# Attention and mixture-of-experts layer on one core: key copies on ScalarE, routing weights kept by token, new orders

## The chip, the cores and the metric

One core of one Trainium2 chip runs the whole layer as a single program. The metric is the device time of one execution in microseconds (us); the table below gives the median of three runs. A core has five instruction streams that only semaphores tie together: TensorE (PE, matmuls), VectorE (DVE), ScalarE (ACT), GpSimd (POOL) and SyncE (SP, which here only issues DMAs). PEld is TensorE's weight load.

## What is computed

Eight sequences of 128 tokens and 256 columns go through two residual blocks. The first is an mLSTM-style attention with 16 heads of 16 columns; the second is a mixture of 8 experts of which every token uses its 2 best, beside a shared feed-forward part.

```python
x = x + xattn(layernorm(x), ctx, ctx)     # D = exp(log_D - max), C = qk*D, h = C @ v / normalizer, head norm
x = x + ffn(layernorm(x))
# in ffn:
top_p, top_i = top_k(softmax(x @ gate_w.T), 2)
combine = zeros((n, E)).at[arange(n)[:, None], top_i].set(top_p)
out_e = einsum('enf,ecf->enc', silu(h1) * h2, expert_proj)
y = einsum('ne,enc->nc', combine, out_e) + sigmoid(x @ shared_gate_w.T) * shared
```

## The kernel before

Every engine's program is written by hand as small steps (functions), and a table per engine (`PE_AT`, `ACT_AT`, `DVE_AT`, `POOL_AT`, `SP_AT`) gives each instance of a step a number, its tick. The loop `for t in range(END)` of an engine emits the steps whose tick is `t`; steps with the same tick come in the order of that loop's body. So the ticks set nothing but the order of instructions on each engine. Waits on semaphores do the rest, and an engine that waits holds all that stands behind it.

The work falls into stages that run into one another:

- **Head.** Rows of x are normed, transposed to queries (`q_columns`, `qk_columns`), and the gates of a set of sequences (`SETS`: 2, 4 and 2 of them) give running maxima (`gate_rows`), which SP writes to DRAM and reads back, spread over all partitions, into four buffers `Z` (`maxima_out`, `maxima_in`). Beside them the keys of each sequence are copied twice, each copy with the heads of one parity zeroed (`key_parities`, on POOL, one 128x512 instruction per sequence), so that 32-row matmuls see one head. `centred_values` on POOL prepares the values.
- **Attention.** 16 units (sequence b, half u; n = 2b+u). Each goes POOL `mask` (L495), ACT `decays` (8 exponentials, L626), PE `scores` (L1161, 16 matmuls), DVE `scores` (L864, twice), PE `outputs` (L1177). The scores of unit n+1 wait for DVE to have read those of unit n; `Z` of unit n+4 waits for `outputs` of unit n.
- **Heads.** Per sequence: PE `output_columns`, ACT `heads`, DVE `norms` and `head_variances`, then the inverse square root of 16 variances: for the first `EARLY` = 2 sequences on ACT by a logarithm and an exponential (`scales`), for the others on POOL by a power (L505 in `scaled_heads`). POOL multiplies (L506, L510), DVE adds and norms again, ACT and DVE split the row into two fp16 parts in `xrow` (`high_rows` L673, `low_rows` L904).
- **Shared part and routing.** For each group g of 2 sequences, 6 chunks: PE `shared_up` (L1243), ACT tanh, DVE `features` (L1003, L1006), PE `shared_down` (L1257), DVE `shared_out` (L1014). Routing: `route`, `ranks`, `route_part2`, `places` on DVE give each token its two slots in a DRAM table `xs` that is sorted by expert. `row_weights` on POOL (L478 to L488) puts the token's number and its two weights beside the row in `xrow` (width `XW` = 258), and `rows_out` scatters the rows by four indirect DMAs per group (L526). POOL also makes the low parts of the expert weights (`low_weights`, L468, 8 pieces). `xs` is filled beforehand by ten DMAs of about 0.9 MB (`fill`). The greatest weight of each table is found in pieces on DVE (L797), spread by a matmul (L1145) and turned into scales (L805 to L813).
- **Experts.** 23 tiles of 128 rows: SP fetches a tile of `xs` (`xg`), PE transposes it (L1266), multiplies (L1284), transposes the features (L1295, L1296), multiplies again (L1306). DVE multiplies the result by the row's weight (`expert_out`, L1035) and POOL scatters it to `ys` (L533).
- **Last stage.** SP reads both contributions of each sequence, POOL adds them (`pairs`, L540), DVE adds the rest (L1041), SP stores.

`kT` and `xg` share memory, as do the expert buffers and `w_ex`, so some tiles carry the other's name in the profile.

## Time and profile before

| | |
|---|---|
| median of 3 runs | 242.24 us (239.94 to 243.57) |
| the profiled execution | 240.4 us |
| its span, first to last instruction | 238.6 us |
| busy share of the span | PE 75%, DVE 68%, POOL 60%, ACT 54% |
| mean granted TensorE clock | 0.81 of full |
| head, to the first mask | 0 to 27 us |
| attention, with heads and the first of the shared part | 27 to 119 us |
| rest of the shared part, routing and scatter | 119 to 162 us |
| experts | 162 to 222 us |
| last stage | 222 to 238.6 us |

A busy share says little here, since the stages differ in what ends last. The rows are read in three ways: windows show how full each engine is in a stretch; the chain of waits follows the end of the program back from releaser to releaser; the timeline of one engine shows its gaps and what ended them. The span's time plus 1.8 us is the time of that execution.

### The profile page before, as it was taken

How to read it: one execution, taken by the hardware profiler on the slowest of the kernel's cores; microseconds unless marked ns; L12 is line 12 of the kernel's file. 1: busy time of each engine (PE TensorE's matmuls, PEld its weight loads, DVE VectorE, ACT ScalarE, POOL GpSimd, SP SyncE). 2: the span in 40 equal slices, each digit the busy share in tenths (PEclk: the TensorE clock that was granted, in tenths of full speed). 3: DMA queues.
4: the chain of work that ended last, by engine and by line, in shares of the span. 5: the costliest groups of instructions: out<-in, count | busy, mean ns of one | idle time of the engine just before them, and what ended most of it. 6: DMA issues, size and time to landing. Idle time of an engine off the chain costs nothing.

```text
span 238.6 us, 4917 instructions
## 1 busy us (share of the span) xinstructions
PE 179.9 (75%) x1505; PEld 139.3 (58%) x1505; DVE 162.3 (68%) x413; ACT 129.1 (54%) x352; POOL 143.0 (60%) x197
## 2 busy tenths in 40 slices
PE   0867589679569596699899959886999999997000
PEld 0635457457457475487587838764687888885000
DVE  2789686998575999969998798872345545543034
ACT  2132397797866899788697304212465565552000
POOL 6889951320786898689678987740034444444264
PEclk9976655555555779799999988998899999999755
DMA  6999974699999879820001000223433333110295
GB/s 204 356 280 351 404 298 173 207 281 252 257 315 280 236 270 278 318 91 0 3 0 65 29 0 22 69 90 86 115 110 113 113 95 112 45 68 22 62 282 184
DMA packets 28409, 38.98 MB, mean 163 GB/s; under 512 B 3036, under 2 KB 21344, under 8 KB 28384
## 3 DMA queue, kind: packets, MB, share of 16 engines
q1 hardware_dynamic: 25504, 33.60, 45.5%
q0 software_dynamic: 1872, 4.22, 5.1%
q10 hardware_dynamic: 1008, 0.85, 1.3%
q8 instruction: 13, 0.21, 0.4%
q14 instruction: 12, 0.10, 0.1%
HBM read 24.68 MB, written 14.89 MB: 166 GB/s over the span
## 4 chain that ended last, share of the span: by engine, by line
PE 36%; DVE 22%; POOL 21%; issue 8%; DMA 7%; ACT 3%; SPq 1%; ACTq 1%; DVEq 0%; POOLq 0%
PE pQ L1284 9%; PE pM L1306 8%; PE pQ L1161 7%; DVE Z L864 6%; POOL xs L526 5%; POOL kT L446 3%; PE pT L1266 2%; POOL hst L505 2%; DMA Z<-ys 2%; PE pO L1177 2%; ACT Z L626 2%; DMA bias_sb<-bias_g 2%; PE pU L1243 2%; DVE x_sb L888 2%; POOL rstd L441 1%
## 5 line engine op out<-in xcount | busy, mean ns | idle before, releaser
L533 POOL DMA_INDIRECT ys<-w_ex,kT x23 | 22.6, 983 | 41.8 <-DVE w_ex L1035 41.8
L626 ACT ACTIVATE Z<-Z,a_tm 128x128 f32<-128x128 f32 x128 | 39.3, 388 | 5.6 <-POOL Z L495 5.6
L1243 PE MATMUL pU<-x2T,up 128*128 128x256 f16 x264 | 34.6, 289 | 9.7 <-DVE w_up L1006 9.7
L1243 PEld LDWEIGHTS pU<-x2T,up 128*128 128x128 f16 x264 | 26.2, 103 | 16.4 <-DVE w_up L1006 7.0
L1161 PE MATMUL pQ<-q_sb,kT 32*128 32x128 f32 x256 | 28.3, 384 | 9.3 <-DVE Z L864 9.3
L1161 PEld LDWEIGHTS pQ<-q_sb,kT 32*128 32x128 f32 x256 | 24.3, 277 | 14.5 <-issue 8.5
L495 POOL TENSOR_SCALAR_AFFINE_SELECT Z<-Z 128x1024 f32<-128x1024 f32 x16 | 17.9, 1120 | 16.3 <-DMA Z<-m_rows 16.3
L864 DVE SCALAR_TENSOR_TENSOR Z<-pQ,Z 128x512 f32<-128x512 f32 x32 | 20.5, 683 | 9.3 <-PE pQ L1161 6.0
L1024 DVE SCALAR_TENSOR_TENSOR w_ex<-w_ex,pQ 128x176 f32<-128x176 f32 x23 | 7.8, 338 | 26.8 <-ACT w_ex L717 26.8
L1284 PE MATMUL pQ<-ex,w_ex 128*128 x138 | 25.3, 321 | 0.8 <-issue 0.8
L1257 PE MATMUL pD<-w_dn,w_up 128*128 128x256 f32 (+1 forms) x96 | 25.5, 399 | 0.0
L1306 PE MATMUL pM<-wd_ex,w_ex 128*128 x92 | 23.9, 382 | 1.3 <-DVE w_ex L1035 0.7
L735 ACT ACTIVATE w_up<-pU,unscale 128x256 f32<-128x256 f32 (+1 forms) x24 | 11.1, 469 | 16.6 <-PE pU L1243 15.6
L526 POOL DMA_INDIRECT xs<-xrow,slot x16 | 16.3, 1016 | 4.9 <-issue 4.1
L1257 PEld LDWEIGHTS pD<-w_dn,w_up 128*128 128x128 f32 (+1 forms) x96 | 17.2, 195 | 3.2 <-issue 1.3
L1306 PEld LDWEIGHTS pM<-wd_ex,w_ex 128*128 128x128 f32 x92 | 16.4, 190 | 4.2 <-issue 2.0
L505 POOL TENSOR_TENSOR hst<-hst,half 128x16 f32<-128x16 f32 x6 | 17.6, 2930 | 1.0 <-DVE hst L883 1.0
L724 ACT ACTIVATE w_ex<-pO 128x256 f32<-128x256 f32 x23 | 8.8, 384 | 15.9 <-PE pO L1296 15.8
L1284 PEld LDWEIGHTS pQ<-ex,w_ex 128*128 128x128 f16 x138 | 12.9, 100 | 6.3 <-issue 1.2
L709 ACT ACTIVATE w_ex<-pT 128x512 f16<-128x512 f16 x23 | 13.6, 593 | 5.2 <-PE pT L1266 5.2
L1177 PE MATMUL pO<-Z,va 128*32 128x128 f32 x256 | 15.1, 377 | 1.5 <-DVE Z L864 1.5
L717 ACT ACTIVATE w_ex<-pQ,unscale 128x176 f32<-128x176 f32 x23 | 9.4, 407 | 8.1 <-PE pQ L1284 8.1
(172 smaller groups left out, 376.9 us busy)
## 6 DMA issues: line engine op xcount, KB each, us to landing
Z<-m_rows SPq DMA_DIRECT2D x16, 512.0 KB, 5.4
xs<-pad SPq DMA_DIRECT2D x5, 903.0 KB, 8.9
xs<-pad SPq DMA_DIRECT2D x5, 774.0 KB, 8.6
kT<-xs SPq DMA_DIRECT2D x23, 129.0 KB, 2.1
w_ex<-up_ex SPq DMA_DIRECT2D x4, 704.0 KB, 7.7
wd_ex<-down_ex SPq DMA_DIRECT2D x4, 512.0 KB, 8.9
Z<-ys SPq DMA_DIRECT2D x8, 256.0 KB, 5.0
x_sb<-x SPq DMA_DIRECT2D x8, 128.0 KB, 4.3
```

The costliest lines, as they stand in the source:

```text
L495: pool.affine_select(out=z, in_=z, compare_op=ALU.is_ge, fill=FAR, base=0, pattern=[[0, UH], [1, S]], channel_multiplier=-1).then_inc(z_ok, 1)
L505: link(pool.tensor_tensor(hst[:, r, 4, :], hst[:, r, 3, :], half[:, :], ALU.pow))
L526: pool.indirect_dma_start(out=xs[:, :], out_offset=bass.IndirectOffsetOnAxis(ap=slot[:, b, c:c + 1], axis=0), in_=xrow[:, b % (2 * GB), c, ...
L533: pool.indirect_dma_start(out=ys[:, :], out_offset=bass.IndirectOffsetOnAxis(ap=to, axis=0), in_=y_ex[:, j % YR, :], in_offset=None, bound ...
L626: last = act.activation(Z[:, n % ZB, i, :], Z[:, n % ZB, i, :], ACT.Exp, bias=a_tm[:, h:h + 1], scale=-1.0)
L864: dve.scalar_tensor_tensor(out=z[:, k], in0=pQ[k][:, :].rearrange("p (c i) -> p c i", c=2), scalar=DH ** -0.5, in1=z[:, k], op0=ALU.mult, ...
L1161: last = pe.matmul(pQ[k][:, i * S:(i + 1) * S], kT[j:j + 32, b, e, c, :], q_sb[j:j + 32, b, c, :], start=True, stop=True)
L1177: last = pe.matmul(pO[32 * g:32 * g + 32, (2 * c + u) * S:(2 * c + u + 1) * S], va[:, b, at:at + 32], Z[:, n % ZB, i, :], start=True, stop ...
L1243: last = pe.matmul(pU[n % 2][:, w * TOK:(w + 1) * TOK], up16[:, c, a, w, kk, :], x2T[:, g % 2, part_x, kk, :], start=(kk == 0 and i == 0), ...
L1257: last = pe.matmul(pD[:, b * E:(b + 1) * E], h_ff[f2, n % 4, b * S:(b + 1) * S], w_dn[f2, c, :], start=(b == 0 and c == 0), stop=(c == NC_ ...
L1284: last = pe.matmul(pQ[j % 2][:, 0:2 * FM], xT[:, j % 2, 2 * part_x + kk, :], w.rearrange("p w e f -> p w (e f)"), start=(kk == 0 and i == ...
L1306: last = pe.matmul(pM[:, 0:E], hT[:, j % 2, i, :], w[:, i, :], start=(i == 0), stop=(i == 1))
```

## The change

1. `key_parities` goes from POOL (one 128x512 instruction per sequence) to ACT (two 128x256 copies per sequence with a scale per partition).
2. The two routing weights of a token no longer travel with its row. `row_weights` writes them to a tile `share` in token order, and `rows_out` waits for the slots and copies the token number itself; `XW` is 257. `expert_out` copies instead of multiplying. In the last stage POOL's `pairs` is gone; DVE's `final_out` does two multiply-adds.
3. `EARLY` is 4: the inverse roots of four sequences are made on ACT.
4. In the expert loop `value_load` (the register with the tile's expert) stands before the tile's transpose instead of between transpose and multiply.
5. All tables of ticks are new.

```diff
-XW = E + 2
+XW = E + 1
...
-EARLY = 2
+EARLY = 4
...
+SP_AT = dict(up=[52, 58, 73, 86], ex=[64, 77, 214, 223], mrow=[76, 122, 283], Z=[89, 96, 103, 147, 154, 172, 191,
...
-            def key_parities(b):
-
-                pool.wait_ge(in_k[b], 16)
-                pool.tensor_tensor(kT[:, b].rearrange("p e c s -> p e (c s)"),
-                                   k_sb[:, b].rearrange("p c s -> p (c s)").unsqueeze(1).to_broadcast([P, 2, E]),
-                                   par.unsqueeze(2).to_broadcast([P, 2, E]), ALU.mult).then_inc(kT_ok, 1)
...
                 pool.wait_ge(slot_ok, g + 1)
-                if g >= 2:
-                    pool.wait_ge(xs_in[g - 2], 2 * GB * 16)
-                pool.tensor_copy(xrow[:, q0:q0 + GB, :, E].bitcast(I32), tok[:, b0:b0 + GB, :])
...
-                    last = pool.tensor_tensor(xrow[:, q0:q0 + GB, c, E + 1], part[:, :, 0], part[:, :, 1], ALU.add)
+                    last = pool.tensor_tensor(share[:, b0:b0 + GB, c], part[:, :, 0], part[:, :, 1], ALU.add)
...
-                pool.wait_ge(weight_ok, g + 1)
+                b0, q0 = GB * g, GB * (g % 2)
+                if g >= 2:
+                    pool.wait_ge(xs_in[g - 2], 2 * GB * 16)
+                pool.wait_ge(slot_ok, g + 1)
+                pool.tensor_copy(xrow[:, q0:q0 + GB, :, E].bitcast(I32), tok[:, b0:b0 + GB, :]).then_inc(tok_ok, 1)
+                pool.wait_ge(tok_ok, g + 1)
...
-            def pairs(b):
-
-                pool.wait_ge(yt_in[b], 16)
-                pool.tensor_tensor(yt[:, b, 0], yt[:, b, 0], yt[:, b, 1], ALU.add).then_inc(pair_ok, 1)
...
+            def key_parities(b):
+
+                if b == 0:
+                    act.wait_ge(in_const, 16)
+                act.wait_ge(in_k[b], 16)
+                for e in range(2):
+                    last = act.activation(kT[:, b, e].rearrange("p c s -> p (c s)"), k_sb[:, b].rearrange("p c s -> p (c s)"),
+                                          ACT.Copy, scale=par[:, e:e + 1])
+                last.then_inc(kT_ok, 1)
...
-                dve.tensor_scalar(y_ex[:, j % YR, :], pM[:, 0:E], xg[:, j % XR, E + 1:E + 2], None,
-                                  ALU.mult).then_inc(ey_ok, 1)
+                dve.tensor_copy(y_ex[:, j % YR, :], pM[:, 0:E]).then_inc(ey_ok, 1)
...
-                dve.wait_ge(pair_ok, b + 1)
+                if b == 0:
+                    dve.wait_ge(weight_ok, NG)
+                dve.wait_ge(yt_in[b], 16)
                 dve.wait_ge(y_ok, b + 1)
-                dve.tensor_tensor(o_sb[:, b, :], y_sb[:, b, :], yt[:, b, 0], ALU.add).then_inc(o_ok, 1)
+                dve.scalar_tensor_tensor(out=y_sb[:, b, :], in0=yt[:, b, 0], scalar=share[:, b, 0:1], in1=y_sb[:, b, :],
+                                         op0=ALU.mult, op1=ALU.add).then_inc(added, 1)
+                dve.wait_ge(added, b + 1)
+                dve.scalar_tensor_tensor(out=o_sb[:, b, :], in0=yt[:, b, 1], scalar=share[:, b, 1:2], in1=y_sb[:, b, :],
+                                         op0=ALU.mult, op1=ALU.add).then_inc(o_ok, 1)
...
+                experts[j] = pe.value_load(expert_of[0:1, j:j + 1], min_val=0, max_val=NEX - 1)
                 free(T_BEFORE, ("xt", j))
```

**POOL ahead of the last two scatters.** This is the order on POOL from the low weights (`ex`) before group 2's scatter to that scatter (`xs<-xrow,slot`), before the change:

```order
L468 TENSOR_TENSOR ex<-w_ex,ex 128x704 x2
L515 TENSOR_SCALAR ve<-mv 128x1
L516 TENSOR_TENSOR rstd<-ve,half 128x1
L468 TENSOR_TENSOR ex<-w_ex,ex 128x704
L478 COPY xrow<-tok 128x4
L479 TENSOR_TENSOR place<-place 128x16
L480 TENSOR_TENSOR place<-place 128x16
L482 TENSOR_TENSOR place<-place 128x2x4 x2
L485 TENSOR_TENSOR place<-place 128x2x2 x2
L488 TENSOR_TENSOR xrow<-place 128x2 x2
L526 DMA xs<-xrow,slot 8320x258 x4
```

And the same place of the changed kernel, to the scatter of group 3:

```order
L460 TENSOR_TENSOR ex<-w_ex,ex 128x704
L504 TENSOR_SCALAR ve<-mv 128x1
L505 TENSOR_TENSOR rstd<-ve,half 128x1
L460 TENSOR_TENSOR ex<-w_ex,ex 128x704 x3
L515 COPY xrow<-tok 128x4
L520 DMA xs<-xrow,slot 8320x257 x4
L460 TENSOR_TENSOR ex<-w_ex,ex 128x704
L515 COPY xrow<-tok 128x4
L520 DMA xs<-xrow,slot 8320x257 x4
```

The weights (`place`) of groups 2 and 3 no longer stand ahead of a scatter; they follow the last one. Three pieces of `ex` stand between the last `rstd` and group 2's scatter, and one more between the scatters.

**DVE at the scales of the expert weights.** `wpow<-pM` reads what PE's matmul spread; `hst<-xn` and what follows are a head's variances, `x_sb<-x_sb,ht` the addition to the row. Before (the next row, left out, is the scores of unit 7):

```order
L805 TENSOR_REDUCE wpow<-pM 128x1
L806 TENSOR_SCALAR wpow<-wpow 128x1
L807 TENSOR_SCALAR wpow<-wpow 128x1
L809 RECIPROCAL wpow<-wpow 128x1
L810 TENSOR_SCALAR unscale<-wpow 128x1
L811 TENSOR_SCALAR unscale<-unscale 128x1
L813 TENSOR_SCALAR wmul<-wpow 128x1
L881 TENSOR_REDUCE hst<-xn 128x16
L883 SCALAR_TENSOR_TENSOR hst<-hst 128x16
L888 TENSOR_TENSOR x_sb<-x_sb,ht 128x256
L889 BN_STATS st<-x_sb 128x6
L890 BN_AGGR mv<-st 128x2
```

In the changed kernel (`Z<-pQ,Z` here are the scores of units 8 and 9):

```order
L794 TENSOR_REDUCE wmax<-w_ex 128x1
L797 TENSOR_REDUCE wmax<-wmax 128x1
L861 SCALAR_TENSOR_TENSOR Z<-pQ,Z 128x2x256 x2
L802 TENSOR_REDUCE wpow<-pM 128x1
L803 TENSOR_SCALAR wpow<-wpow 128x1
L804 TENSOR_SCALAR wpow<-wpow 128x1
L806 RECIPROCAL wpow<-wpow 128x1
L807 TENSOR_SCALAR unscale<-wpow 128x1
L808 TENSOR_SCALAR unscale<-unscale 128x1
L810 TENSOR_SCALAR wmul<-wpow 128x1
L872 TENSOR_TENSOR hst<-habs,eM 128x16
L861 SCALAR_TENSOR_TENSOR Z<-pQ,Z 128x2x256 x2
```

The scales stood between the scores of units 6 and 7, with a variance and a row's addition behind them. Now they stand behind the scores of unit 8, and only one small `hst<-habs,eM` lies between them and the scores of unit 9.

**PE at the start of the experts.** `pD` is the shared part's second product, `pU` its first, `pT<-cst` the transposes of a fetched tile. Before:

```order
L1257 MATMUL pD<-w_dn,w_up 128x256 x4
L1243 MATMUL pU<-x2T,up 128x256 x18
L1257 MATMUL pD<-w_dn,w_up 128x256 x8
L1266 MATMUL pT<-cst,kT 128x128 x8
L1277 TENSOR_LOAD w_ex
L1277 ISA x2
L1284 ISA
L1284 MATMUL pQ<-ex,w_ex 128x352
```

In the changed kernel:

```order
L1259 MATMUL pD<-w_dn,w_up 128x256 x2
L1245 MATMUL pU<-x2T,up 128x256 x12
L1269 TENSOR_LOAD w_ex
L1269 ISA x2
L1273 MATMUL pT<-cst,kT 128x128 x4
L1245 MATMUL pU<-x2T,up 128x256 x12
L1269 TENSOR_LOAD w_ex
L1269 ISA x2
L1273 MATMUL pT<-cst,kT 128x128 x4
L1287 ISA
L1287 MATMUL pQ<-ex,w_ex 128x352
```

The second products of the last group's six chunks are gone from here: two of them stand between the matmuls of the last three experts, and four behind the last. Two of its first products stand among the first transposes.

**SP and the first units.** Before, SP issued in this order: `w_dn`, the first piece of `up`, the write of the first maxima, `up`, the first piece of `ex`, unit 0, `up`, units 1 and 2, `up`, unit 3. Now it is `up` twice, `ex`, `up`, the write of the maxima, `ex`, `up`, units 0 to 2, a fill, the write of the second maxima, two fills, unit 3. `w_dn` stands between units 6 and 7, and of the ten fills seven (six before) stand ahead of unit 11.

## Rows read from the trace of the kernel before

**Rows 1.** Windows of the span: us, then busy us of each engine, granted clock, DMA share, GB/s.

```profile
27.00:52.00 25.00, 19.86 (x184) 15.26 (x184) 19.64 (x35) 20.71 (x65) 9.52 (x12) 0.50 0.76 252
52.00:82.00 30.00, 21.93 (x212) 16.75 (x212) 22.34 (x54) 22.89 (x76) 18.87 (x21) 0.56 1.01 283
...
121.00:162.00 41.00, 36.06 (x268) 29.34 (x267) 34.01 (x108) 16.53 (x43) 31.13 (x43) 0.96 0.12 40
```

**Rows 2.** Chain of waits that ended last: start us, us, engine, tile, line.

```profile
121.62 2.92 POOL hst L505
...
132.56 2.90 POOL hst L505
...
137.21 3.13 POOL ex L468 x2
...
151.43 0.20 POOL xrow L478
...
157.65 2.89 DMA xs<-xrow,slot
...
162.18 2.13 DMA kT<-xs
...
164.44 0.40 PE pT L1266 x4
...
190.90 0.90 PE pQ L1284 x6
...
193.10 0.90 PE pQ L1284 x6
```

**Rows 3.** VectorE's timeline: start us, us, line, operation, tiles, count, idle before it.

```profile
41.64 1.29 DVE L864 SCALAR_TENSOR_TENSOR Z<-pQ,Z 128x512 f32<-128x512 f32 x2 [0.83 <-PE pQ L1161]
...
49.19 1.29 DVE L864 SCALAR_TENSOR_TENSOR Z<-pQ,Z 128x512 f32<-128x512 f32 x2 [0.55 <-ACT Z L626]
...
57.45 1.29 DVE L864 SCALAR_TENSOR_TENSOR Z<-pQ,Z 128x512 f32<-128x512 f32 x2 [0.87 <-PE pQ L1161]
...
63.03 0.29 DVE L805 TENSOR_REDUCE wpow<-pM 128x1 f32<-128x128 f32 x1 [2.29 <-PE pM L1145]
...
65.99 1.27 DVE L864 SCALAR_TENSOR_TENSOR Z<-pQ,Z 128x512 f32<-128x512 f32 x2
...
84.45 0.42 DVE L888 TENSOR_TENSOR x_sb<-x_sb,ht 128x256 f32<-128x256 f32 x1
...
112.67 1.66 DVE L888 TENSOR_TENSOR x_sb<-x_sb,ht 128x256 f32<-128x256 f32 x1
```

**Rows 4.** Groups by line and form: count, busy us, mean ns, idle us before, releaser.

```profile
L526 POOL DMA_INDIRECT xs<-xrow,slot x16 | 16.3, 1016 | 4.9 <-issue 4.1 <-POOL xrow L488 0.7
...
L468 POOL TENSOR_TENSOR ex<-w_ex,ex 128x704 f16<-128x704 f32 x8 | 12.4, 1566 | 0.0
...
L446 POOL TENSOR_TENSOR kT<-k_sb,cst 128x512 f32<-128x512 f32 x8 | 8.3, 1055 | 0.0
...
L600 ACT ACTIVATE q_sb<-pU 128x256 f32<-128x256 f32 x8 | 2.9, 381 | 3.2 <-PE pU L1113 3.1
```

**Rows 5.** GpSimd's timeline, same columns as rows 3.

```profile
26.89 2.14 POOL L495 TENSOR_SCALAR_AFFINE_SELECT Z<-Z 128x1024 f32<-128x1024 f32 x2
...
117.46 0.19 POOL L478 COPY xrow<-tok 128x4 int32<-128x4 int32 x1 [1.75 <-DVE slot L969]
...
119.51 0.52 POOL L515 TENSOR_SCALAR ve<-mv 128x1 f32<-128x1 f32 x1
```

**Rows 6.** TensorE's timeline before and at the first experts, same columns.

```profile
160.74 2.73 PE L1257 MATMUL pD<-w_dn,w_up 128*128 128x256 f32 x11
...
166.61 1.94 PE L1284 MATMUL pQ<-ex,w_ex 128*128 x6 [0.49 <-issue]
```

**Rows 7.** Timeline of the last stage, same columns.

```profile
231.78 3.30 POOL L540 TENSOR_TENSOR Z<-Z 128x256 f32<-128x256 f32 x4 [0.63 <-DMA Z<-ys]
...
233.57 2.13 DVE L1041 TENSOR_TENSOR ctx_sb<-x_sb,Z 128x256 f32<-128x256 f32 x3 [0.61 <-POOL Z L540]
```

108 lines of the change are left out of this document (52 added, 56 removed).

## Prediction

> **What bounds the kernel now.** I read the windows first, then the chain of waits, then VectorE's timeline in the attention. The windows show three different limits. From 27 to 82 us no engine is full: of 55 us PE is busy 42, DVE 42, ACT 44, and the DMA share goes from 0.76 to 1.01 [rows 1]. From 121 to 162 PE is busy 36 of 41 us, DVE 34 and POOL 31 [rows 1]. The reader is to see that a busy share doesn't tell the bound in either place.
>
> The chain does. From 121.62 us it lies on POOL, nearly without a break, until the last scatter has landed, SP has fetched the first tile and PE transposes it at 164.44 [rows 2]. Then PE sets the pace: one expert tile from 190.90 to 193.10, that is 2.20 us, which its own matmuls fill [rows 2].
>
> In the attention the scores on DVE give the pitch: unit 3 at 41.64, unit 4 at 49.19, unit 6 at 57.45, unit 7 at 65.99 [rows 3]. From unit 4 to unit 6 it is 4.13 us a unit. The steps to unit 4 (7.55) and to unit 7 (8.54) are 3.4 and 4.4 longer. In the second DVE stands 2.29 us at the first of the scales, for PE's spreading matmul [rows 3], and behind them it still does a variance and a row's addition before the scores that all units wait for.
>
> **The change, part by part.** The sum is made against the profiled execution, 240.4 us (span 238.6); the median of the three runs is 1.8 higher.
>
> *Key copies.* POOL loses 8 instructions of 1.055 us, 8.4 in all; ACT gains 16 of about the size of its 128x256 copy, 0.381, so 6.1 [rows 4]. On ACT the query copy of sequence 1 now stands behind the key copies of sequences 2 to 4, and the gates of the first set wait for it, with DVE's maxima and SP's write behind them. On POOL the first mask came straight after the value centring, at 26.89, with no idle time ahead of it [rows 5]; now POOL is free early and the mask starts when unit 0 lands. Early transfers: `w_dn` no longer stands ahead of unit 0, but two more weight pieces do. I take 0 for the head, between -1 and +3.
>
> *Attention.* The order takes the wait at the scales away: they stand behind the scores of unit 8, and the matmul they wait for is followed on PE by other work. I count the whole 4.4 for it. Of the 3.4 at unit 4 I count 1.0, since there the scores waited for ACT's exponentials [rows 3], whose place among ACT's other steps has changed, and such a wait may come back elsewhere; the later start of unit 1, behind two readings of expert weights on DVE, costs 0.4. Sum -5.0, between 0 and -10 (both stalls and a smaller pitch).
>
> *Two more head norms on ACT.* POOL loses two powers of 2.9 us, the length of each [rows 2], in the attention, where POOL is busy 28 of 55 us [rows 1]: 0 on the path, and the pair of short ACT instructions per head is hidden likewise. The logarithms still stand ahead of the first tanh, so no table switch is added.
>
> *From the slots of group 1 to the first tile.* Before: POOL starts on them at 117.46 [rows 5] and the first transposes are at 164.44 [rows 2], 46.98 us. What leaves this stretch: the weights of groups 2 and 3, each 2.05 from the copy to the next step (117.46 to 119.51) less the copy itself, 0.19 [rows 5], together 3.7; one `rstd` that now stands ahead, with the wait behind it, until 121.62, 2.1 less [rows 2, 5]; and one wait of about 1 for slots, of the kind of the 1.75 at 117.46 [rows 5]. What enters: three more pieces of low weights, 1.566 each [rows 4], 4.7. Sum -2.1. The price of the new tiny copy and its wait is counted in what stayed. The cover: the slots of group 3 were there when POOL came to them at 151.43, 14.2 after sequence 7's head was done at 137.21 [rows 2]. In the new order POOL has, after that head, two `rstd`, four pieces of low weights, a scatter of 5.3 (21.2 us for four scatters [rows 4]) and another piece, 15 in all, so the slots are ready with under 1 us to spare. If they are later, all of it is on the path.
>
> *PE must follow.* Its shared work ended at 163.47 (160.74 plus 2.73), only 0.97 ahead of the first transposes [rows 2, 6]. With the tile 7 us earlier that would be the bound. Six chunks of second products leave: 11 of those instructions took 2.73, so a chunk of four is 0.99 and six are 6.0 [rows 6]. With 4.9 idle in that window [rows 1] PE can be some 10 us earlier. Two first products now lie between the first transposes, in gaps that PE had anyway.
>
> *Expert loop.* PE waited 0.49 for its sequencer ahead of the first multiply [rows 6]; the register load now stands ahead of the transposes: -0.5. Inside the loop PE is full, so neither the load nor the cheaper DVE copy changes 2.20. Two chunks among the last tiles fall into PE's gaps there: +0.3. The four others run beside the last scatter.
>
> *Last stage.* Before, the last four pairs take POOL 3.30 from 231.78, and DVE's last additions run to 235.70 [rows 7]. Now DVE does two multiply-adds per sequence, which the trace has not in this form; the bounds are its additions, 0.42 alone [rows 3] and 0.71 beside POOL [rows 7]. The Trainium skill, SBUF — State Buffer, section "SBUF: two separate sides", says that a DVE instruction with two SBUF inputs and a GpSimd instruction that reads SBUF lock each other out for the whole instruction; the trace agrees, 0.71 against 0.42. By the rule the new pairs run at the uncontended length. Eight of them for the last four sequences, with some 0.05 between them, take from 231.78 to 235.5 at 0.42 each and to 237.9 at 0.71. POOL is idle there, so I take 0.46, to 235.8: +0.1.
>
> Sum: 0 - 5.0 - 2.1 - 0.5 + 0.3 + 0.1 = -7.2, so 233.2 for an execution like the profiled one. As the median of before lies 1.8 above it, I give 234.0 for the median.
>
> **The rivals.**
>
> *A. As summed*: 234, chance 0.42, own range 230 to 237.
>
> *B. The attention ends as late as before*, because another wait takes the stall's place; DVE, ACT and PE were each busy over three quarters of that time and the order has many places for one. Then -2.2 is left: 238.5, chance 0.23. For it: the step to unit 4, a wait for ACT, was as long as the one to unit 7. Against: the wait that is taken away has its own row.
>
> *C. The order closes more gaps*, also those behind unit 11, up to the -10 above: 229, chance 0.13.
>
> *D. The low weights block DVE.* The addition to a row took 1.66 at 112.67 and 0.42 at 84.45 [rows 3]; the long one lay beside POOL's low weights, which read SBUF. Four pieces now stand close to the last sequence's additions and norm. Three instructions held for 1.24 each are 3.7, of which under 1 is covered: 233.2 + 2.8 = 236, 236.5 with the median. Chance 0.12. The page on SBUF named above has the same rule, and it speaks against this place of the low weights.
>
> *E. The DMA queues become the bound of the attention; slower.* From 52 to 82 their share is 1.01 at 283 GB/s [rows 1]. A fill of 0.9 MB is 3.2 us of that, a unit's load of 0.5 MB 1.9. Two more fills ahead of unit 3 are 6 us after the early start is used up, and one fill per unit from 8 to 12 makes 5.1 a unit against 4.13, 5 more. With 2.2 gained later: 240.4 + 11 - 2.2 = 249. It decides when unit 3 lands later than ACT is ready for it, that is when its scores come after about 46 us. Against it: share 0.76 from 27 to 52 [rows 1], room for 6 us of transfers. Chance 0.10.
>
> **How the numbers follow.** The forecast is A. The range runs from C's centre to behind B: 228 to 240.5; it leaves out E, and a tail of C. Within 2% of 242.24 is 237.4 to 247.1, about what this kernel's runs can tell from no change. Faster: A but for its edge (0.39), C (0.13), most of D (0.10), a third of B (0.08): 0.70. Same: the rest of these and a little of E, 0.21. Slower: 0.09.
>
> **What would show it.** Right: scores of unit 7 before 62 us and of unit 11 before 79; no wait of over 1 us at the scales; slots of group 1 at 113 or earlier; POOL without idle time from there to the last scatter, first transposes near 157; 2.20 a tile; DVE's last instruction about 12 us after the last scatter to `ys`. Wrong: a wait of POOL for slots between the last two scatters (D, or my thin cover), masks that wait for `m_rows` through units 3 to 12 (E), PE working on the shared part when the first tile has landed (then PE, not POOL, is the bound), or half a clock past 90 us.

## The result and the profile after

The changed kernel takes 238.48 us (median of 20 runs, 235.92 to 241.16) against 241.74 (20 runs) for the one before: ratio 0.987, 95% interval 0.984 to 0.990. The forecast was 234.0. So the sign was right and the size was not: 3.3 us came, not the 7.2 of the sum. In the comparisons below, executions that took over 1.5% longer than the fastest of the same kernel are left out of the ratio, so it can differ from the quotient of the medians.

The profiled execution has a span of 236.6 us (before 238.6). Its windows, as in [rows 1], and one more from 100 to 116 us (before: PE busy 15.59 at clock 0.98):

```profile
27.00:52.00 25.00, 19.04 (x186) 14.61 (x185) 21.68 (x40) 20.73 (x65) 6.98 (x6) 0.57 1.05 288
52.00:82.00 30.00, 26.13 (x248) 19.95 (x250) 23.14 (x55) 25.74 (x87) 16.09 (x23) 0.50 1.03 312
100.00:116.00 16.00, 13.60 (x112) 10.67 (x113) 12.52 (x36) 10.32 (x23) 9.20 (x10) 0.86 0.05 17
121.00:162.00 41.00, 32.77 (x229) 25.38 (x228) 36.62 (x101) 16.94 (x42) 33.38 (x44) 0.92 0.10 37
```

From 121 to 162 VectorE is now busy 36.6 of 41 us, and was 34.0. The timeline of VectorE, same columns as [rows 3]:

```profile
44.83 1.27 DVE L861 SCALAR_TENSOR_TENSOR Z<-pQ,Z 128x512 f32<-128x512 f32 x2
48.40 1.29 DVE L861 SCALAR_TENSOR_TENSOR Z<-pQ,Z 128x512 f32<-128x512 f32 x2
...
57.52 1.29 DVE L861 SCALAR_TENSOR_TENSOR Z<-pQ,Z 128x512 f32<-128x512 f32 x2
61.58 1.27 DVE L861 SCALAR_TENSOR_TENSOR Z<-pQ,Z 128x512 f32<-128x512 f32 x2
...
92.39 1.29 DVE L861 SCALAR_TENSOR_TENSOR Z<-pQ,Z 128x512 f32<-128x512 f32 x2 [1.68 <-ACT Z L621]
...
137.77 1.52 DVE L894 TENSOR_SCALAR x<-x_sb,mv,rstd 128x256 f32<-128x256 f32 x1
139.41 3.74 DVE L901 SCALAR_TENSOR_TENSOR xrow<-x,xrow 128x512 f16<-128x512 f32 x2
...
149.02 2.22 DVE L947 SCALAR_TENSOR_TENSOR rank<-rank,ex 128x16 f32<-128x16 f32 x1
```

Unit 7 starts at 61.58, 4.4 us earlier than in [rows 3], as forecast. But at the end of the list there are instructions of 1.5 to 3.7 us that take 0.4 (L894), 1.3 for two (L901) and 0.17 (L947) alone. What lies beside them stands in the timeline of GpSimd, as in [rows 5]:

```profile
41.11 1.09 POOL L484 TENSOR_SCALAR_AFFINE_SELECT Z<-Z 128x1024 f32<-128x1024 f32 x1 [10.56 <-DMA Z<-m_rows]
...
137.63 4.97 POOL L460 TENSOR_TENSOR ex<-w_ex,ex 128x704 f16<-128x704 f32 x3
143.99 0.19 POOL L515 COPY xrow<-tok 128x4 int32<-128x4 int32 x1 [1.39 <-DVE slot L966]
...
149.67 1.53 POOL L460 TENSOR_TENSOR ex<-w_ex,ex 128x704 f16<-128x704 f32 x1
152.61 0.19 POOL L515 COPY xrow<-tok 128x4 int32<-128x4 int32 x1 [1.41 <-DVE slot L966]
```

POOL makes low weights (`ex`) at 137.63 and 149.67, and then stands idle 1.39 and 1.41 us for the slots that VectorE, held beside it, finished late. That is the sign that the prediction named for rival D. The end of the chain of waits, as in [rows 2]:

```profile
157.24 3.93 DMA xs<-xrow,slot
162.80 2.14 DMA kT<-xs
...
221.27 2.08 DMA ys<-w_ex,kT
```

Set out by the prediction's terms, from the two profiled executions (slots: when VectorE's last instruction on them ended; loop: to the last scatter to `ys`):

| stretch | before | after | difference | forecast |
|---|---|---|---|---|
| start to the slots of group 1 | 117.40 | 115.90 | -1.5 | -5.0 |
| slots of group 1 to first transposes | 47.04 | 49.17 | +2.1 | -2.1 |
| first transposes to first multiply | 2.17 | 1.76 | -0.4 | -0.5 |
| loop | 55.41 | 54.44 | -1.0 | +0.3 |
| last scatter to the end | 16.58 | 15.33 | -1.25 | +0.1 |
| sum | | | -2.0 | -7.2 |

At the first transposes the changed kernel is still 0.6 us behind; all that was gained lies after them, where hardly anything was forecast. The questions are where the attention's 5 us went, and what the stretch behind it lost. One part of that loss stands in the rows above: the last scatter to `xs` landed 3.93 us after its issue, and 2.89 before [rows 2].

### The profile page after: what moved, and what is told of

Its sections match the earlier page's. It is cut to its first block, busy times and chain, and to the rows that moved or that the text cites. A ratio compares the mean times of both kernels' runs of the same rounds, so it can differ in the third digit from the quotient of the medians.

```text
span 236.6 us, 4927 instructions
## 1 busy us (share of the span) xinstructions
PE 184.6 (78%) x1505; PEld 144.3 (61%) x1505; DVE 167.1 (71%) x421; ACT 135.3 (57%) x372; POOL 121.7 (51%) x179
## 4 chain that ended last, share of the span: by engine, by line
PE 45%; DVE 20%; DMA 17%; issue 6%; ACT 4%; POOL 3%; SPq 2%; POOLq 0%; DVEq 0%; ACTq 0%
PE pQ L1287 9%; PE pM L1309 8%; PE pU L1245 8%; PE pQ L1163 7%; DMA Z<-m_rows 5%; PE pO L1179 3%; DMA w_up<-up 3%; DVE Z L861 3%; DMA m_rows<-Mrow 3%; PE pT L1273 2%; DMA Z<-ys 2%; PE pD L1259 2%; DMA xs<-xrow,slot 2%; DVE xrow L901 2%; PE pT L1130 2%
## 5 line engine op out<-in xcount | busy, mean ns | idle before, releaser
L1245 PE MATMUL pU<-x2T,up 128*128 128x256 f16 x264 | 37.5, 304 | 7.8 <-DVE w_up L1003 7.6
L1245 PEld LDWEIGHTS pU<-x2T,up 128*128 128x128 f16 x264 | 27.9, 109 | 16.6 <-issue 7.7
L1163 PE MATMUL pQ<-q_sb,kT 32*128 32x128 f32 x256 | 31.2, 414 | 8.5 <-DVE Z L861 8.5
L1163 PEld LDWEIGHTS pQ<-q_sb,kT 32*128 32x128 f32 x256 | 26.8, 304 | 13.5 <-DVE Z L861 7.0
L1287 PE MATMUL pQ<-ex,w_ex 128*128 x138 | 24.4, 313 | 0.0
L1259 PEld LDWEIGHTS pD<-w_dn,w_up 128*128 128x128 f32 (+1 forms) x96 | 17.7, 198 | 4.2 <-DVE x_sb L1011 1.2
L719 ACT ACTIVATE w_ex<-pO 128x256 f32<-128x256 f32 x23 | 8.8, 384 | 15.8 <-PE pO L1299 15.8
L1179 PE MATMUL pO<-Z,va 128*32 128x128 f32 x256 | 15.6, 386 | 0.0
L494 POOL TENSOR_TENSOR hst<-hst,half 128x16 f32<-128x16 f32 x4 | 11.9, 2968 | 4.1 <-DVE hst L880 4.1
L1000 DVE SCALAR_TENSOR_TENSOR w_up<-w_up,pU 128x256 f32<-128x256 f32 (+1 forms) x24 | 9.9, 414 | 5.1 <-ACT w_up L730 4.8
```

The source lines that it names most:

```text
L1163: last = pe.matmul(pQ[k][:, i * S:(i + 1) * S], kT[j:j + 32, b, e, c, :], q_sb[j:j + 32, b, c, :], start=True, stop=True)
L1179: last = pe.matmul(pO[32 * g:32 * g + 32, (2 * c + u) * S:(2 * c + u + 1) * S], va[:, b, at:at + 32], Z[:, n % ZB, i, :], start=True, stop ...
L1245: last = pe.matmul(pU[n % 2][:, w * TOK:(w + 1) * TOK], up16[:, c, a, w, kk, :], x2T[:, g % 2, part_x, kk, :], start=(kk == 0 and i == 0), ...
L1259: last = pe.matmul(pD[:, b * E:(b + 1) * E], h_ff[f2, n % 4, b * S:(b + 1) * S], w_dn[f2, c, :], start=(b == 0 and c == 0), stop=(c == NC_ ...
L1287: last = pe.matmul(pQ[j % 2][:, 0:2 * FM], xT[:, j % 2, 2 * part_x + kk, :], w.rearrange("p w e f -> p w (e f)"), start=(kk == 0 and i == ...
```

## Experiments

### Where the low weights stand

**e1_low_last.** Theory "lock" (rival D) against "VectorE's own work".

```diff
-elo=[422, 428, 487, 515, 525, 532, 538, 566]
+elo=[422, 428, 487, 515, 580, 583, 586, 589]   # rows_out 3 at 573
```

> The changed kernel with one move: POOL makes the last four pieces of the low expert weights (4 to 7) behind the last scatter to xs instead of ahead of it, so that no 128x704 subtraction of POOL lies beside VectorE's work for groups 2 and 3. In the changed kernel the slots of group 2 were written at 143.86, those of group 3 at 152.48 (POOL stood idle 1.39 and 1.41 us for them), and the first transposes ran at 165.07. Theory 'lock': VectorE is held by POOL's reads; then its waits of 1.2 to 2 us beside the pieces go, the slots of group 3 come 3 us earlier or more (149 or before), the first transposes too (162), and the time falls from 238.5 to about 235.5. Theory 'VectorE's own work': from 100 to 162 VectorE is busy 54 of 62 us, and what it does, not what holds it, sets the slots; then the slots of group 3 move by less than 1 us (151.5 to 152.5), POOL only idles longer ahead of them, and the time stays within 1 us of 238.5. In both the four pieces (6.3 us) end before the first multiply of the expert loop needs them.

245.8 us, ratio 1.022 (1.015 to 1.028): slower than either kernel. Timelines of POOL and VectorE:

```profile
149.59 0.19 POOL L515 COPY xrow<-tok 128x4 int32<-128x4 int32 x1 [1.19 <-DVE slot L966]
...
155.15 5.92 POOL L460 TENSOR_TENSOR ex<-w_ex,ex 128x704 f16<-128x704 f32 x4
...
161.11 0.23 DVE L973 TENSOR_TENSOR w_ex<-pM,num 128x64 f32<-128x64 f32 x1 [9.95 <-POOL ex L460]
```

The slots of group 3 are ready 3.0 us earlier (149.46 instead of 152.48) and the last scatter is issued by 155.12 instead of 158.21. So the lock theory holds where it was to be tested. What I had overlooked: `tables`, which tells SyncE what to fetch, builds its lists in the memory of `w_ex` and therefore waits for POOL's last piece, 9.95 us.

**e5_lists_apart.** The same with the lists elsewhere.

```diff
+at, spare = 0, k_sb[:, :].rearrange("p b c s -> p (b c s)")
 owns, at = carve(at, 2, NEX, NEX), at + 2 * NEX * NEX
...
 def tables():
-    dve.wait_ge(elo_ok, NEX)
```

(The wait goes to the first `expert_features`.)

> The changed kernel with the last four pieces of the low expert weights behind the last scatter, as in the run before it, but now the lists of tiles and experts (the step tables on VectorE) are built in the memory of the keys, which is free by then, instead of in that of w_ex, so that they need not wait for POOL's last piece. That run showed the last scatter issued at 155.12 instead of 158.21 and then 9.95 us of VectorE waiting for POOL at the lists. If the pieces' place was worth what it seemed, SyncE now fetches the first tile 3 us earlier: first transposes near 162 instead of 165.07, and 235.5 instead of 238.5. Theory 'PE next': PE is busy 16.5 of 20 us between 146 and 166 with the shared part, so it cannot start the loop 3 us earlier; then the transposes come early but the loop's pace is held back by the shared work between them, the last tile's product (219.65) moves by under 1.5 us, and the time is 237 to 238.

235.6 us, ratio 0.974 (0.965 to 0.982), against 0.987 of the changed kernel. Timelines of POOL and PE:

```profile
147.92 0.19 POOL L516 COPY xrow<-tok 128x4 int32<-128x4 int32 x1 [1.18 <-DVE slot L967]
...
153.52 5.94 POOL L461 TENSOR_TENSOR ex<-w_ex,ex 128x704 f16<-128x704 f32 x4
...
160.61 0.38 PE L1274 MATMUL pT<-cst,kT 128*128 128x128 f16 x4 [1.58 <-DMA kT<-xs]
```

From the slots of group 1 (115.27) to the transposes it is now 45.3 us instead of 49.2; the prediction's sum for this stretch was 44.9. PE followed. Groups of VectorE by form (count, busy, mean ns) of the changed kernel from 116 to 152:

```profile
L901 DVE SCALAR_TENSOR_TENSOR xrow<-x,xrow 128x512 f16<-128x512 f32 x4 | 5.0, 1295 | 0.1
L894 DVE TENSOR_SCALAR x<-x_sb,mv,rstd 128x256 f32<-128x256 f32 x3 | 2.9, 957 | 0.0
L947 DVE SCALAR_TENSOR_TENSOR rank<-rank,ex 128x16 f32<-128x16 f32 x2 | 2.4, 1198 | 0.1
```

and of e5_lists_apart from 115 to 148:

```profile
L902 DVE SCALAR_TENSOR_TENSOR xrow<-x,xrow 128x512 f16<-128x512 f32 x4 | 2.6, 687 | 1.4 <-ACT xrow L669 1.4
L895 DVE TENSOR_SCALAR x<-x_sb,mv,rstd 128x256 f32<-128x256 f32 x3 | 1.8, 583 | 0.0
...
L948 DVE SCALAR_TENSOR_TENSOR rank<-rank,ex 128x16 f32<-128x16 f32 x2 | 0.3, 174 | 0.1
```

Same instructions, 10.3 us of them against 4.7.

**e9_six_last.** Pieces 2 and 3 as well (`elo=[422, 428, 578, 579, 580, 583, 586, 589]`).

> The kernel with the lists apart (235.6), and two more pieces of the low expert weights (2 and 3) behind the last scatter, six in all. If POOL's pieces hold VectorE wherever they stand, the instructions beside pieces 2 and 3 (1.50, 0.77 and 0.71 for rank comparisons that take 0.29 alone, between 126 and 131 us) come down by some 2 us, the slots of group 3 come near 146 instead of 147.79, and the time falls by 1 to 2 us, to 234. Against it: six pieces are 9 to 9.5 us of POOL, so the last ends that long after the last scatter is issued, and ScalarE's first copy of the expert loop waits for it; the first transposes follow the scatter after 7.1 us. So the loop may start only 9.5 us after the scatter: then 2 us are lost at the loop and the time is 235.5 to 236.5.

233.5 us, ratio 0.960 (0.946 to 0.973): the lowest median of all here, 4% under the kernel before. The times alone don't tell it from e5_lists_apart, whose interval overlaps; the traces do, by slots that come 2.5 us earlier. Slots of group 3 at 145.25, last scatter issued by 150.96, first transposes at 158.38; POOL's six pieces ended at 159.9, and the first multiply came 2.5 us behind the transposes (1.75 in e5_lists_apart), which is the price named.

**e16_pieces_early.** The last two pieces too are moved from beside VectorE's routing work, to an earlier place.

```diff
-elo=[422, 428, ...], whi=[..., 402, 420, ...]
+elo=[336, 350, ...], whi=[..., 330, 349, ...]
```

> The kernel with six pieces of low weights last (233.5; 232.2 at its profiled speed), and the other two pieces early: ScalarE's copies for them ahead of unit 13's and 14's exponentials, POOL's subtractions ahead of the masks of units 14 and 15. In all runs of the new order VectorE's instructions between unit 14 and the slots of group 1 are 3.3 us longer than alone, beside these two pieces. If that is their price, it goes (1.5 to 2 us, since VectorE also waits there) and the time falls to 231.5; but ScalarE's two copies (about 1 us each) now stand ahead of exponentials in a stretch where VectorE waits for ScalarE: if that is dearer, unit 13 and 14 come 1 to 2 us later and the time stays at 233 to 235.

234.1 us, ratio 0.963 (0.955 to 0.970): no gain. VectorE's instructions between unit 14 and the slots of group 1 are 1.0 us longer than alone instead of 3.3, but it stands idle 3.5 us instead of 1.9. The slots of group 1 come at 116.2 (115.6).

**e14_before_lists_apart.** Does the kernel before carry the same loss? Its pieces 5 to 7 (`elo=[..., 580, 583, 586]`) go last, the lists go apart.

> The kernel before with the lists in the memory of the keys and the low weights 5 to 7 behind the last scatter: the edit that took 3 us off the changed kernel. If the lock is a loss that both kernels carry, 3 us come off here too, near 238.5. If it was brought in by the new order, which moved pieces 3 to 6 beside the additions and norms of the last sequence, VectorE is hardly freed here (between the slots of group 1 and 3 its instructions are 2.8 us longer than alone before, 8.5 in the changed kernel, 3.0 in the one with the lists apart); what is left is POOL's own 4.7 us on the chain ahead of the last two scatters, of which the slots of group 3 (151.07, POOL came to them at 151.43) let at most 0.5 to 1.5 through: 240 to 241.

239.6 us, ratio 0.977 (0.968 to 0.986), more than I expected. Last scatter issued by 155.58 instead of 158.62. So the old order paid some 2.5 us of this loss as well. From the slots of group 1 to the last scatter it is 41.2 us before, 42.3 after; without the pieces 38.7 and 38.2. So the pieces cost 4.1 us in the new order and 2.5 in the old. Of the difference between the two kernels they explain 1.6 us; the rest of what they cost had been there all along, unseen, since it looked like work.

### Is the attention on the path?

**e6_delay_unit7, e7_delay_group2.** Ten idle copies on VectorE, in one kernel ahead of unit 7's scores, in the other ahead of sequence 6's part.

```diff
+if t == 253:      # e7: 500
+    for _ in range(10):
+        link(dve.tensor_copy(idle[:, 1, :], idle[:, 0, :]))
```

> The changed kernel with ten copies of 128x256 on VectorE, some 3 to 4 us that do nothing, straight ahead of the scores of unit 7. It puts back a delay of the size that the change took away there. If the attention is on the path that sets the end, as the prediction had it, all of it comes out at the end: slots of group 1 at 119.5 instead of 115.9, time 242. If the gain of the attention is lost behind it anyway, because the work behind unit 14 is the bound, the delay is swallowed: unit 12 is later by 3 to 4 us, the slots of group 1 by under 1.5, the time by under 1.5 (238.5 to 240).

> The same ten idle copies on VectorE, but ahead of sequence 6's part of group 2's and 3's work (tick 500, near 134 us). Theory 'VectorE bounds the stretch from 100 to 162': all of the delay (3 to 4 us) comes out at the last scatter (161.5 instead of 158.2) and at the end, 242. Theory 'POOL bounds it', as the prediction's sum had it: POOL's waits for slots were 1.4 each, so it comes out as well but for nothing that POOL could hide. If less than half comes out, PE or the landing of the scatter is the bound there.

The copies of e7_delay_group2, by tile (min, median and max ns; first and last start):

```profile
L1067 DVE COPY idle<-idle x10: 293/294/766, 131.9 to 135.7; 128x256 f32<-128x256 f32 x10
```

Some 4 us in each. e6_delay_unit7: 242.8 us, ratio 1.004 (0.999 to 1.009); against 0.987 that is 1.7%, 4.0 us (2.5 to 5.5 by the intervals). e7_delay_group2: 243.4 us, ratio 1.009 (1.004 to 1.014), 5 us; the last scatter is issued by 162.59, 4.4 later. A delay at either place comes out at the end, in full as far as the intervals tell. So the attention is on the path, and "given back because something else is the bound" falls. That a delay costs doesn't say what an earlier unit gains; the next run is on that.

**e4_scales_later.** Only the move to which the prediction gave the 4.4 us, made in the kernel before (`wscales=[149, 260]`, was 229).

> The kernel before with one move on VectorE: the scales of the expert weights stand behind the scores of unit 8 instead of ahead of those of unit 7 (tick 229 to 260). Both theories expect the scores of unit 7 near 61.6 instead of 65.99, since the wait of 2.29 us for PE's spreading matmul and what stands behind it goes. The prediction's step says that the attention is on the path and these 4.4 us come off the time: 241.7 to 237.5. Theory 'given back': the units behind it wait for their masks (the loads of the maxima share the queues with the fills) or VectorE has the same work left, so that the scores of unit 12 (98.48), the slots of group 1 (117.4) and the first transposes (164.4) move by under 1.5 us: 240.5 to 242.

243.8 us, ratio 1.003 (0.993 to 1.013). Timelines of POOL and VectorE:

```profile
63.31 0.72 POOL L510 TENSOR_TENSOR ht<-ht,lnsc 128x256 f32<-128x256 f32 x1
...
64.07 1.29 DVE L888 TENSOR_TENSOR x_sb<-x_sb,ht 128x256 f32<-128x256 f32 x1 [2.76 <-POOL ht L510]
...
65.95 1.27 DVE L864 SCALAR_TENSOR_TENSOR Z<-pQ,Z 128x512 f32<-128x512 f32 x2
```

Both theories miss: unit 7 starts at 65.95 (before 65.99). With the wait for PE gone, the addition to the row waits 2.76 us for POOL's head, which stands behind a mask that waits for its load. The 2.29 in [rows 3] covered a second wait of the same length.

**e2_unit3_first.** `Z=[89, 96, 103, 104, ...]`, was 147: unit 3's load ahead of the fills.

> The changed kernel with one move: SP issues the load of unit 3's maxima right behind that of unit 2, ahead of the first three fills of xs (in the changed kernel it stood behind them and landed at 41.0, and its mask waited 10.6 us). Theory 'queues': the order of the DMAs sets the pitch of the attention; then unit 3's scores come near 42 instead of 44.8, and those of the units up to 12 some 2 to 3 us earlier than 92.4. Whether this shows in the time: theory 'the attention is on the path' says 2 to 3 us less, about 236; theory 'VectorE's own work behind it' says that the slots of group 1 (115.9) and the first transposes (165.1) move by under 1 us and the time stays at 238 to 239. Theory 'no queue': unit 3 is not earlier than 44 because PE or ACT is late in any case, nothing moves.

240.2 us, ratio 0.993 (0.982 to 1.004), the same as the changed kernel within what it tells. The mask of unit 3 ran at 31.14 instead of 41.11, and its scores at 45.04 instead of 44.83: "no queue" is right. In the changed kernel masks wait for their loads 36 us in 13 waits (before 16 us in 5), and at unit 3 it cost nothing. That holds for unit 3 alone. The changed kernel's chain of waits does run through loads of maxima further on, here ahead of unit 11, and no run moved those:

```profile
66.55 6.08 DMA m_rows<-Mrow
...
72.64 4.81 DMA Z<-m_rows
...
77.59 1.09 POOL Z L484
...
79.95 1.29 DVE Z L861 x2
```

**e10_tanh_later.** In e5_lists_apart the first tanh goes behind unit 14's exponentials (`tanh=[374, ...]`, was 355).

> The kernel with the lists apart, and ScalarE's first tanh, with the table load ahead of it, behind the exponentials of units 12 to 14 instead of ahead of those of unit 12. In the changed kernel VectorE waited 1.68 us for ScalarE ahead of unit 12's scores (92.39) and PE 3.33 for VectorE, and PE's clock was at half for a part of 98 to 121. Theory 'this wait was one of the places where the gain went': unit 12 comes 1 to 2 us earlier, the slots of group 1 too, the time falls by 1 to 2 us, to 234. Theory 'taken in by other idle time': the first features come later and the slots of group 1 stay where they are (115.3), the time stays at 235.6, within 0.8.

236.0 us, ratio 0.979 (0.969 to 0.988). Unit 12 at 92.52 instead of 94.49, slots of group 1 at 115.60 instead of 115.27: taken in by other idle time.

### What the parts are worth

**e11_parity_on_pool** (part 1 undone in e5_lists_apart) and **e12_early_2** (part 3 undone).

```diff
+POOL_AT parity=[27, 34, 42, 46, 64, 68, 72, 77]    # e11; gone from ACT_AT
...
-EARLY = 4                                          # e12
+EARLY = 2
```

> The kernel with the lists apart, part 1 of the change undone: the key copies go back to POOL, at the ticks they had before, and off ScalarE. The prediction put part 1 at 0 between -1 and +3. If so, the time stays at 235.6 within 1. Rival: POOL's eight copies of 1.06 us each held VectorE in the head. In the kernel before VectorE had done 2.4 us less of its work when unit 0's scores came, at the same time (30.5); then part 1 was worth about 2 us, unit 4's scores come 1 to 2 us later than 49.15, and the time is 237 to 238.

> The kernel with the lists apart, part 3 of the change undone: the inverse roots of sequences 2 and 3 by POOL's power again (2.9 us each), not by ScalarE. The prediction put part 3 at 0: POOL is little more than half busy there. If so, units 8 to 12 keep their times (67.4, 94.5) within 0.5 and the time stays at 235.6. Rival: POOL's two powers stand back to back ahead of the mask of unit 12 and the second norms, and VectorE's additions to the rows of sequences 2 and 3 come 3 to 6 us later; then the slots of group 0 and 1 move by 2 us or more and the time is 237.5 or more.

e11_parity_on_pool: 239.1 us, ratio 0.984 (0.977 to 0.991) against 0.974: part 1 is worth 2.4 us here, not 0, but the two intervals overlap, and the difference is only about as large as its own uncertainty. Unit 0 starts at 34.28 instead of 30.80; that profiled execution took 241.0 us, above the median, so the 3.5 us are rather too many. e12_early_2: 241.1 us, ratio 0.996 (0.991 to 1.001): part 3 is worth 5.4 us. POOL's timeline shows how:

```profile
76.46 2.91 POOL L495 TENSOR_TENSOR hst<-hst,half 128x16 f32<-128x16 f32 x1
...
80.83 2.91 POOL L495 TENSOR_TENSOR hst<-hst,half 128x16 f32<-128x16 f32 x1
...
85.19 1.09 POOL L485 TENSOR_SCALAR_AFFINE_SELECT Z<-Z 128x1024 f32<-128x1024 f32 x1
```

The mask of unit 12 starts at 85.19 instead of 79.25, and unit 12's scores are 5.2 us later. POOL is idle enough on average; at this place two heads stand ahead of a mask.

**e13_parts_1_3** (parts 1 and 3 in the order of before, `EARLY = 4`, `scales=[229, 245, 262, 292]`).

> The kernel before with parts 1 and 3 alone: key copies on ScalarE (at the ticks they have in the changed kernel) and the inverse roots of sequences 2 and 3 on ScalarE, all else in the order of before. The prediction priced both at 0: 241.5. In the new order undoing them cost 2.4 and 5.4 us. If they are worth this by themselves, the time is 234 to 236 and the new order brought nothing; if the old order has other waits in the same places (unit 3 to 7, low weights of group 1), under half of it shows: 239 to 241.

243.3 us, ratio 0.989 (0.984 to 0.994): 2.6 us by the ratio, a third of the 7.8 that undoing both cost in the new order. It is the second of the two expectations, under half. Its profiled execution doesn't show where: the slots of group 1 come at 118.10, later than before.

**e3_weights_by_token** (part 2 alone in the order of before, weights of groups 2 and 3 at 574 and 575).

> The kernel before with part 2 of the change alone (routing weights in token order, copy in place of the product in the expert loop, two multiply-adds per sequence in the last stage), all tables as before, but for the weights of groups 2 and 3, which POOL makes behind the last scatter to xs. By the prediction's sum: POOL loses 3.7 us between 117.46 and 157.65, the last stage costs +0.1, so 241.7 becomes 238.1. Theory 'VectorE's own work': the slots of group 3, not POOL, set the last scatter; the loop starts at most 1 us earlier (group 3's weights stood between its slots and its scatter, about 2 us of it are on the path in any case) and, if the last stage is worth 1 us by itself as the two traces hint (2.0 us of the span's gain lie behind 162 us), 238.5 to 239.5. The place to look at: time from the last scatter to ys to the end, 16.6 us before (222.02 to 238.6), 15.3 with the change (221.27 to 236.6): the theory 'the last stage gained' expects 15.3 here, the prediction's price 16.7.

243.2 us, ratio 1.007 (0.997 to 1.017): nothing. From the last scatter to `ys` to the end it is 15.2 us, as the "last stage gained" theory has it, but the slots of group 1 come at 120.59 and the last scatter to `xs` 2.9 us later: PE has clock 0.82 from 100 to 116 instead of 0.98. The 3.7 us taken off POOL are hardly seen either. From the slots of group 1 to the last scatter it is 41.0 us instead of 41.2, because the slots of group 3 come 35.3 us behind those of group 1 (before 33.7). And that scatter landed 4.04 us after its issue instead of 2.89.

**e8_downs_first** (the last group's chunks ahead of the loop: `down=[..., 610, 610, 611, 613, 613, 614]`, features and tanh with them).

> The changed kernel with the last group's shared chunks put back ahead of the expert loop (the last two first products and all six second products on PE, the last two tanh on ACT, the last two features and the group's output on VectorE), as the kernel before had them. The prediction's step says that PE must follow: six second products are 6.0 us of PE, and it had 3 us of slack at most; then the first transposes move from 165.07 to 168 or later and the time rises by 3 to 5 us, less what the loop gets back (1 us), to about 241. If PE's place was not needed, because POOL and VectorE set the start of the loop, it stays within 1 us of 238.5.

Its four executions took 241.6, 245.8, 245.8 and 248.0 us, ratio 1.020 (1.012 to 1.029). The profiled one is that of 241.6, 3.1 more than the changed kernel's. Timeline of PE:

```profile
98.95 2.79 PE L1245 MATMUL pU<-x2T,up 128*128 128x256 f16 x24
...
165.21 2.95 PE L1259 MATMUL pD<-w_dn,w_up 128*128 128x256 f32 x12
168.09 0.40 PE L1273 MATMUL pT<-cst,kT 128*128 128x128 f16 x4
```

The last scatter is issued by 155.18, 3.0 us earlier than in the changed kernel, and the transposes run at 168.09, 12.9 behind it instead of 6.9. "PE must follow" is right. That the 6.0 us of the prediction come out to the tenth is luck: this kernel also puts two first products ahead of the loop, beside the six second ones.

**e15_pool_at_end** (four idle additions on POOL when the last contributions have landed, in e5_lists_apart).

> The kernel with the lists apart and four additions of 128x256 on POOL, of which nothing is used, when the last contributions have landed (228.5), so that POOL's last work ends near 231.5, 0.5 us before the last store lands. The trace of the kernel before has POOL's closing drain end 3.3 us behind its last addition and 0.6 behind the store of the last rows, and the program ends with it. If the end waits for POOL's drain, the program ends near 235 instead of 232.4 (+2.5 us, time 238); if the drain were only waiting for the others, 232.5 to 233 (235.6 to 236).

239.7 us, ratio 0.986 (0.978 to 0.995). POOL's timeline:

```profile
232.76 2.95 POOL L565 TENSOR_TENSOR idle<-idle 128x256 f32<-128x256 f32 x4 [10.56 <-DMA Z<-ys]
```

The last store landed at 237.0; POOL's closing drain ran from 235.90 to 239.16 and the program ended at 239.4. The last contributions had landed 6.7 us before that; in e5_lists_apart it is 3.9. From the landing of the last store to the end it is 2.4 us, in e5_lists_apart 0.4. The end waits for the drain.

**e17_old_order** (all four parts, the order of before) and **e18_old_order_lists** (the same with the lists apart and pieces 3 to 7 last).

> All four parts of the change, in the order of the kernel before (its ticks throughout; the ticks of the key copies as in the changed kernel, the two new head norms of ScalarE behind their variances, the weights of groups 2 and 3 behind the last scatter). It differs from the changed kernel by the order alone. The prediction's sum without the order: 0 for parts 1 and 3, -3.7 for the weights taken off POOL's chain, -0.5 for the loop, +0.1 for the end, 237.4. By the runs: parts 1 and 3 by themselves -2.6, the last stage -1.3, weights and register load up to -1.5: 236 to 237.5, that is ratio 0.975 to 0.98 where the changed kernel has 0.987; then the new order brought nothing. If the new order is worth what the prediction says (5.0 in the attention), this one is slower than the changed kernel, above 240.

> The run before it with the lists in the memory of the keys and the low weights 3 to 7 behind the last scatter. If the two gains add up as they did in the new order (changed kernel 238.5, lists apart 235.6, six pieces last 233.5), this gives 233 to 234.5, the same as the best in the new order: the orders are then worth the same. If the old order keeps its stalls at units 4, 7 and 12 (3 to 4 us each) as real losses, it stays at 236 or above.

e17_old_order: 240.6 us, six executions from 232.2 to 241.8, four of them above 240; the ratio 0.968 (0.958 to 0.978) rests on the two fastest. Against 238.5 that leaves the new order's own worth open, between a loss of 4.6 us and a gain of 2.1. e18_old_order_lists: 246.2 us, ratio 0.997 (0.992 to 1.001). By its number this is the second expectation, 236 or above, but not for the reason given there. It issues the last scatter by 149.98, earliest of all, and transposes at 166.54. Timelines of VectorE and POOL:

```profile
149.35 8.08 DVE L986 TENSOR_SCALAR k_sb<-k_sb 1x23 int32<-1x23 f32 x1
...
150.01 7.39 POOL L462 TENSOR_TENSOR ex<-w_ex,ex 128x704 f16<-128x704 f32 x5
```

An instruction on 23 numbers takes 8.08 us, until POOL's five pieces are through. With the scatter so early the lists had not been finished when the pieces began; in e9_six_last they had. PE stood 9.1 us for features of the same held VectorE, until 158.83, and then had its shared work to do, so that it was not ready for the first tile before 166.5. So this run doesn't tell what the old order is worth with the pieces last.

## Why the prediction was wrong, step by step

**The attention, "I count the whole 4.4 for it".** The size at unit 7 was right and its cause was not (e4_scales_later): luck. The larger mistake is the measure. Unit 14 starts 11.4 us earlier, the slots of group 1 only 1.5. I added up, for each kernel, how long VectorE's instructions take when nothing holds them (a short duration of each form over all runs), as its work done by that point:

| | unit 4 | unit 7 | unit 14 | slots 1 | slots 3 |
|---|---|---|---|---|---|
| time before | 49.19 | 65.99 | 111.47 | 117.40 | 151.07 |
| time after | 48.40 | 61.58 | 100.08 | 115.90 | 152.48 |
| work done before | 34.4 | 48.0 | 82.4 | 86.7 | 115.4 |
| work done after | 36.9 | 46.4 | 74.2 | 84.2 | 112.7 |
| lead (time less work) | -3.2 | -2.8 | -3.2 | +1.0 | +4.1 |

At unit 14 the new order has 8.2 us less of VectorE's work behind it, so of 11.4 us about 3.2 are real. The count is an estimate: if the shortest tenth of each form's durations is taken, the lead at unit 14 is 4.0. Either way 4.2 or 4.3 us are lost by the slots of group 1, and two things are seen in this stretch: VectorE's instructions are 3.3 us longer than alone (before 2.0), and it stands idle 3.4 us (before 0.3). PE's timeline:

```profile
93.74 1.67 PE L1163 MATMUL pQ<-q_sb,kT 32*128 32x128 f32 x16 [3.33 <-DVE Z L861]
...
99.91 4.99 PE L1245 MATMUL pU<-x2T,up 128*128 128x256 f16 x24
```

24 first products took 4.99 us at half clock; in e8_downs_first, at full clock, 2.79. PE had waited 3.33 us just before, but in e8_downs_first it had waited 3.33 as well, so this wait doesn't tell the two apart. In that kernel and in e5_lists_apart, with clock 1.00 and 0.99 from 100 to 116, the step from unit 14 to these slots is 13.7 us instead of 15.8. The clock is the nearest cause of 2.1 us; that was seen in several traces, and no run set it. That VectorE's lead was lost in this way is read from traces and not shown by an experiment: e16_pieces_early took away most of the held time here and gained nothing, and what the new order is worth by itself stays open (e17_old_order).

**From the slots of group 1 to the first tile, "Sum -2.1".** Measured +2.1, and e1_low_last and e5_lists_apart take 3 to 4 us back. The step that failed is the cover, "the slots are ready with under 1 us to spare", which took VectorE's durations from the old order. The +2.1 has three parts. The slots of group 3 came 36.6 us behind those of group 1, before 33.7: +2.9, with VectorE's instructions 8.5 us longer than alone instead of 2.8. The last scatter was issued 5.7 us behind them, before 7.5: -1.8, and this is all that the 3.7 for the weights brought, since slots and not POOL set that scatter. The third part was no term of the sum: the last scatter landed 1.0 us later after its issue. The same is seen in all 16 kernels with part 2 (3.92 to 4.69 us), and in none of the four without it (2.87 to 3.13). Part 2 narrowed the rows; why the landing is later no run tells. Rival D named the mechanism and priced it at 2.8, with a chance of 0.12 that was too low: [rows 3] showed 1.66 against 0.42 beside the same POOL instructions. The Trainium skill, SBUF — State Buffer, section "SBUF: two separate sides", has it as a lock held for a whole instruction. The 1.52 at 137.77, which ended with one piece of POOL, and the 3.74, two instructions held for one piece each, agree with that. The 2.22 doesn't quite: it began 0.65 before POOL's piece, while POOL was issuing a scatter. The 8.08 goes beyond.

**Parts 1 and 3 at 0.** 2.4 (not clear of noise) and 5.4 us inside the new order. "POOL is busy 28 of 55 us" was the argument, an average over a stretch in which every mask comes in order behind a head.

**The last stage, +0.1.** The multiply-adds took 0.48 each, I had 0.46. (The 0.71 "beside POOL" is a mean of three: the two held ones took 0.93 and the last 0.41.) The 1.25 us come from elsewhere: before, the closing drain of POOL, busy with pairs until 235.08, ended at 238.37, 0.7 after SyncE had seen the last store; and the last landing of `yt` is followed by the end after 3.8 us instead of 4.8.

**The loop, +0.3.** -1.0. The first to the third multiply took 3.44 us (before 4.31); after that 2.19 a tile in both. I did not look for its cause.

**Right:** that PE had to follow; the register load at -0.5 (-0.4); 2.20 a tile; unit 7 before 62. E did not decide: the masks waited, as it said, but unit 3's scores came at 44.8, under its 46. Unit 11 came at 79.95, not before 79, and there the chain does run through a load of maxima. The result is B's number, 238.5, by luck and by another way: units came much earlier than before, and it was the work behind them that ended hardly earlier. B's own sum is 238.2, and with the 0.8 that A adds for the median it would have been 239.0.

## What to carry to other kernels

When an order is laid out anew, an earlier unit is no gain until the work that was put behind it has been counted. A wait in a row is worth its length only if nothing else was late by as much: look up what the next instruction needs, and when that was ready. And before a long GpSimd instruction is moved, read how long VectorE's instructions take beside such ones; a busy VectorE may be one that is held, and the kernel before may be paying as well.
